# A graph network in one kernel: self products moved into the counting stage, one-hots made twice, and another schedule in four edge stages

### What is the reference?

```python
# block 0: relations
xr = einsum('nd,rde->rne', x, W_rel); msg = xr[edge_type, src] + b_rel[edge_type]
agg = segment_sum(msg, dst)
xs = einsum('nd,tde->tne', x, W_self)            # the "self products"
h = relu(xs[node_type, arange(N)] + b_self[node_type] + agg)
# block 1, three layers
agg = segment_sum(x[src], dst) / max(cnt, 1)
h = layernorm(agg @ W_l[i].T + x @ W_r[i].T + b[i]) * ln_g[i] + ln_b[i]; x = relu(h) + x
# block 2, four layers
m = relu(x[src] + edge_attr @ We + be); agg = segment_sum(m, dst)
h = ((1 + eps) * x + agg) @ W1 + b1; h = relu(batchnorm(h)); x = relu(h @ W2 + b2)
# block 3
h = (segment_sum(x[src], dst) / max(deg, 1)) @ W_l + b + x @ W_r; h = h * sigmoid(h)
```

### Which lines change?

The self products of the first node type (20 groups of three) are put between the tiles of the counting stage, from tile 20 on, one group every three tiles; ScalarE takes them out of one bank. So the first gathered buffers lose four places in `work`. One-hots of the edge targets: before, nine of 21 groups of four tiles were kept aside in DRAM during the edge stage of the relations, three at its end, and nine made again in the mean layers; now 18 are made again there and stored from SyncE's queue. In the edge layers the queue has 16 buffers: the first 16 rest tiles, and every other one after them, are filled ahead (23 in place of 15), and VectorE adds the term to 6 tiles in place of 14. The fills are spread over the stretch between two edge stages. The split of W2 moves from the edge stage to behind the first transposes; node rows plus `be` are made by VectorE out of the banks, not by GpSimd; the W1 products start before the last two transposes, high parts first; scatters run four tiles behind.

```diff
-GA = 12
+GA = 8
-QR = 10
+QR = 16
-LAG = 3
-EARLY = 10
+LAG = 4
+SET_T, SET_G, SET_W1, SET_W2 = 5, 8, 10, 14
+SET_AT = (3, 6)
-SETS = (TL + 1) // 2
-ADDS = TL // 2
+SETS = QR + (TL - QR + 1) // 2
+ADDS = TL - SETS
-KEPT = 9
-MADE = [KEPT * i // NL1 for i in range(NL1 + 1)]
+AGAIN = ((0, 3, 6, 9), (9, 11, 14, 15), (15, 18))
-FILL_AT = [0] + [6 + j * 62 // 14 for j in range(1, NREL * NT)]
+FIRST_FILL, FILL_STEP = 20, 3
+FILL_AT = [-1] * NT + [21 + j * 48 // 9 for j in range((NREL - 1) * NT)]
...
+        def prefilled(k):
+            return k < QR or (k - QR) % 2 == 0
... # gpsimd
-                    gp.wait_ge(c_used, min(i // 5, NCF + NCL - 1))
+                    gp.wait_ge(c_used, min((i + 1) // 4, NCF + NCL - 1))
-                if k % 2 == 0:
-                    gp.wait_ge(q_set, SETS * l + k // 2 + 1)
+                if prefilled(k):
+                    gp.wait_ge(q_set, SETS * l + sets(k))
                     gp.indirect_dma_start(Q[k % QR][:, :], None, xb_d, row, compute_op=ALU.add)\
                         .then_inc(q_in[k % QR], 16)
... # tensor, counting; the same call stands in the loop over rest tiles
+            def first_fill(t):
+                j, late = divmod(t - FIRST_FILL, FILL_STEP)
+                if not late and 0 <= j < NT * KT:
+                    if j == 0:
+                        pe.wait_ge(rec_rows, 1)
+                        pe.wait_ge(rec_low, 1)
+                    fill(j)
             for g in range(NCF):
                 pe.wait_ge(cnt_made, g + 1)
                 for k in range(CG):
                     t = g * CG + k
+                    first_fill(t)
... # tensor, before the edge stage of the relations
-            pe.wait_ge(rec_rows, 1)
-            pe.wait_ge(rec_low, 1)
-            for done in range(KT):
-                fill(done)
-            done += 1
+            done = NT * KT
... # tensor, edge layers
-                for n in range(NT):
-                    pe.wait_ge(g_made, l * NT + n + 1)
-                    transposes(n, H[0:R, n, :])
+                for n in range(3):
+                    g_transposes(n)
                 pe.wait_ge(w_split, wpieces(WJ_L2[l]))
                 for i, (o, h) in enumerate(HJOBS):
+                    if i == 1:
+                        g_transposes(3)
+                        g_transposes(4)
+                    for b in (HI, LO):
+                        if i == 0:
+                            pe.wait_ge(tr_out if b else tr_hi, TR_L2[l] + 3)
+                        if i == 2:
+                            pe.wait_ge(tr_out if b else tr_hi, TR_L2[l] + NT)
... # scalar, relations
-                if t % SK == SK - 1 and KEPT <= t // SK < NG - SR:
-                    s_store(t // SK)
... # scalar, edge layers
-                    if i in W2_HIGH:
-                        w_high(13 + 2 * l, W2_HIGH.index(i))
+                    if i in SET_AT:
+                        queue_set(l, SET_W2 + SET_AT.index(i))
+                if l < NL2 - 1:
+                    for k in range(SET_T):
+                        act.wait_ge(z_made, l * TE + STEP[TF + QR + k] + 1)
+                        queue_set(l + 1, k)
+                for n in range(3):
+                    tr_high(GBANK[n], GT, n, TR_L2[l] + n + 1)
+                w_highs(13 + 2 * l)
+                if l < NL2 - 1:
+                    for k in range(SET_T, SET_G):
+                        queue_set(l + 1, k)
... # vector, mean layers (in several places)
+            onehots_again(AGAIN[0][0], AGAIN[0][1])
... # vector, edge layers
-                    if i in W2_LOW:
-                        w_low(13 + 2 * l, W2_LOW.index(i))
-                for n in range(NT + 2):
-                    if n < NT:
-                        g_tile(n)
-                    if n >= 2:
-                        tr_low(n - 2, GT, n - 2, TR_L2[l] + n - 1)
+                for n in range(3):
+                    g_tile(n)
+                for n in range(3):
+                    tr_low(GBANK[n], GT, n, TR_L2[l] + n + 1)
+                for n in range(3, NT):
+                    g_tile(n)
+                for k in range(KT):
+                    w_low(13 + 2 * l, k)
+                    if k >= 2:
+                        tr_low(GBANK[k + 1], GT, k + 1, TR_L2[l] + k + 2)
...
+                        v.scalar_tensor_tensor(out=H[0:R, n, :], in0=ps[0:R, n, :], scalar=0.0, in1=BEB[0:R, :],
+                                               op0=ALU.max, op1=ALU.add).then_inc(xb_made, 1)
```

More of the change, by code:

```diff
@@ L44 @@
 MR = 4
-QR = 10
+QR = 16
+QL = 10
 NREC = 4
@@ L219, in build @@
         L0 = L1.bitcast(F32)
-        Q = [at(l_at, TF * P * 4 + 2048 * i, f"queued{i}", [P, D]) for i in range(QR)]
-        BEB = at(l_at, TF * P * 4 + 2048 * QR, "be_rows", [P, D])
-        WEB = at(l_at, TF * P * 4 + 2048 * (QR + 1), "we_rows", [P, D])
+        Q = [at(l_at, TF * P * 4 + 2048 * i, f"queued{i}", [P, D]) for i in range(QL)]
+        Q += [at(a_at, APAD * 4 + 2048 * i, f"queued{QL + i}", [P, D]) for i in range(QR - QL)]
+        BEB = at(l_at, TF * P * 4 + 2048 * QL, "be_rows", [P, D])
+        WEB = at(l_at, TF * P * 4 + 2048 * (QL + 1), "we_rows", [P, D])
         SS = at(l_at, 0, "onehot_src_b", [P, 2, CG, P], BF16)
@@ L231, in build @@
         G = [W[0][:, i // KT, i % KT, :].bitcast(F32) for i in range(2 * KT)] + G
-        G = [at(h_at, 2048 * (i + 1), f"first_gathered{i}", [P, D]) for i in range(NT - 1)] + G
         assert len(G) == GA + GR and 2048 * (GR - 21 - GX) <= APAD * 4
-        assert AHEAD * 4096 <= 4 * CG * P and MR * 4096 <= g_off and g_off + 2048 * 13 <= 52224 and TF * P * 4 + 2048 * (QR + 2) <= 52224
+        assert AHEAD * 4096 <= 4 * CG * P and MR * 4096 <= g_off and g_off + 2048 * 13 <= 52224 and TF * P * 4 + 2048 * (QL + 2) <= 52224
+        assert 2048 * (QR - QL) <= APAD * 4
         OHL = at(l_at, 0, "slot_low", [EP, 2, SG, P], F32R)
@@ L445, in arrival, with landed, sets, adds @@
             return i // 2 if i < GA else GA // 2 + (i - GA) % GR
+        def landed(i):
+            return 32 if i < GA else 16 * ((i - GA) // GR + 1)
+        def prefilled(k):
+            return k < QR or (k - QR) % 2 == 0
+        def sets(k):
+            return sum(prefilled(j) for j in range(k + 1))
+        def adds(k):
+            return k + 1 - sets(k)
         def queue_landed(l, k):
@@ L487, in node_rows, with again_store @@
                         sp.dma_start(xb_d[n * R + lo:n * R + hi, :], H[lo:hi, n, :]).then_inc(xb_out, 16)
+            def again_store(first, last):
+                for g in range(first, last):
+                    sp.wait_ge(s0_made, NG + g + 1)
+                    sp.dma_start(s_d[:, SK * g:SK * g + SK, :], S[:, g % SR, :, :].bitcast(F32)).then_inc(s_out[g % SR], 16)
             for t, d in ((e_src, src), (e_dst, dst), (e_typ, etype), (e_w, ew)):
@@ L550, in _ @@
             bias_load(2, B1 + 2)
+            again_store(AGAIN[1][0], AGAIN[1][1])
             w_load(11)
+            again_store(AGAIN[1][1], AGAIN[1][3])
             w_load(12)
@@ L582, in _ @@
                     s_load(l, g)
+                if l < NL2 - 1:
+                    sp.wait_ge(q_set, SETS * (l + 1))
+                    sp.wait_ge(q_add, ADDS * (l + 1))
+                    web_load(l + 1)
                 w_load(14 + 2 * l)
@@ L655, in queue_rows @@
                 else:
-                    if k >= QR:
-                        gp.wait_ge(z_made, l * TE + STEP[TF + k - QR] + 1)
+                    gp.wait_ge(z_made, l * TE + STEP[TF + k - QR] + 1)
                     gp.indirect_dma_start(Q[k % QR][:, :], None, xb_d, row).then_inc(q_in[k % QR], 16)
+            gp.wait_ge(beb_in, 16)
+            for n in range(NT):
+                gp.wait_ge(x_made, XM_L3 - NT + n + 1)
+                gp.tensor_tensor(H[0:R, n, :], X[0:R, n, :], BEB[0:R, :], ALU.add).then_inc(xb_made, 1)
             for l in range(NL2):
-                gp.wait_ge(beb_in, 16 * (l + 1))
-                for n in range(NT):
[L663 to L667, removed]
                 gp.wait_ge(xb_out, 32 * NT * (l + 1))
@@ L771, in _, with fill @@
                 zeros(b)
+            def fill(j):
+                i, k = divmod(j, KT)
+                t, n = divmod(i, NT)
+                if k == 0:
+                    if n == 0:
+                        pe.wait_ge(w_split, wpieces(NREL + t))
+                    if t == 0 and n:
+                        pe.wait_ge(self_out, n)
+                    elif i == NT:
+                        pe.wait_ge(deg_made, 1)
+                    elif t:
+                        pe.wait_ge(self_out, max(i - 2, NT))
+                for a, b in THREE:
+                    mm = pe.matmul(ps[0:R, FBANK[i % 3] if t else 7, :], XT[:, a, k, n * R:(n + 1) * R],
+                                   W[(NREL + t) % 2][:, b, k, :],
+                                   start=k == 0 and (a, b) == THREE[0], stop=k == KT - 1 and (a, b) == THREE[-1])
+                if k == KT - 1:
```

(62 more changed lines are left out.)

52 lines of the change are left out of this document (21 added, 31 removed).

### What did one profiled run look like?

One profiled execution on the slowest core, in us unless ns is written; L12 is line 12 of the kernel. 1 busy time (PEld: TensorE's weight loads), 2 busy tenths in 40 slices (PEclk: granted clock), 3 DMA queues, 4 the chain that ended last, 5 costly groups with the idle time before them and its releaser, 6 DMA issues.

```text
span 931.7 us, 13338 instructions
## 1 busy us (share of the span) xinstructions
PE 827.4 (89%) x3565; PEld 595.4 (64%) x3565; DVE 707.8 (76%) x1269; ACT 519.3 (56%) x992; POOL 276.4 (30%) x245
## 2 busy tenths in 40 slices
PE   2979889899879999959999999999999999999896
PEld 1667445677557778746567665676656766668664
DVE  7997846699776868677986679876799758987635
ACT  2277102566564423336885568755677557774656
POOL 3000477475000000024550255402654035530000
PEclk9889756999979999989999999999999999999998
DMA  5323277488162220327782197822888138870101
GB/s 114 111 69 92 82 205 247 132 286 281 52 246 85 62 80 22 126 73 197 167 204 76 50 233 175 201 71 67 232 181 216 35 104 201 181 188 1 45 1 56
DMA packets 59287, 122.22 MB, mean 131 GB/s; under 512 B 9096, under 2 KB 22698, under 8 KB 59221
## 3 DMA queue, kind: packets, MB, share of 16 engines
q0 software_dynamic: 20048, 52.18, 23.5%
q1 hardware_dynamic: 36581, 64.56, 23.0%
q10 hardware_dynamic: 2592, 4.61, 1.3%
HBM read 105.60 MB, written 15.73 MB: 130 GB/s over the span
## 4 chain that ended last, share of the span: by engine, by line
PE 71%; DVE 16%; ACT 7%; issue 4%; DMA 1%; ACTq 0%; SPq 0%; DVEq 0%
PE ps L1010 15%; PE ps L685 11%; PE ps L987 10%; PE ps L1026 6%; PE ps L1042 6%; PE ps L811 5%; PE ps L877 3%; PE ps L934 3%; PE ps L790 3%; DVE z_parts L1889 2%; PE ps L677 2%; ACT slot_recs L1104 2%; PE ps L779 2%; DVE w L1410 1%; DVE st L1689 1%
## 5 line engine op out<-in xcount | busy, mean ns | idle before, releaser
L1010 PE MATMUL ps<-z_parts,onehot_dst 128*125 128x512 f32 x664 | 205.7, 414 | 7.2 <-DVE z_parts L1889 3.3
L1889 DVE SCALAR_TENSOR_TENSOR z_parts<-ps,z_parts 128x512 fp32r<-128x512 f32 x216 | 147.7, 687 | 43.2 <-ACT z_parts L1315 42.2
L685 PE MATMUL ps<-w,xT 128*125 128x512 f32 x660 | 172.0, 414 | 5.1 <-DVE w L1410 5.1
L1315 ACT ACTIVATE z_parts<-ps 128x512 fp32r<-128x512 f32 x216 | 128.9, 598 | 80.9 <-PE ps L987 80.6
L987 PE MATMUL ps<-x_parts,gather_lhs 128*128 x432 | 141.9, 413 | 19.1 <-DVE x_parts L1856 9.8
L1010 PEld LDWEIGHTS ps<-z_parts,onehot_dst 128*125 128x125 f32 x664 | 109.7, 185 | 75.2 <-issue 57.1
L685 PEld LDWEIGHTS ps<-w,xT 128*125 128x125 f32 x660 | 127.5, 197 | 37.0 <-issue 6.8
L653 POOL DMA_INDIRECT queued<-node_rows,srci x60 | 96.2, 1603 | 91.8 <-ACT queued L1262 75.7
L667 POOL TENSOR_TENSOR work<-x_cur,be_rows 125x512 f32<-125x512 f32 x20 | 25.7, 1289 | 311.9 <-ACT x_cur L1073 181.7
L987 PEld LDWEIGHTS ps<-x_parts,gather_lhs 128*128 128x128 f32 x432 | 79.7, 191 | 52.6 <-issue 36.7
L1889 DVE SCALAR_TENSOR_TENSOR z_parts<-queued,z_parts 128x512 fp32r<-128x512 f32 x116 | 79.4, 684 | 5.6 <-ACT z_parts L1315 4.9
(11 more groups left out here) (284 smaller groups left out, 1165.8 us busy)
## 6 DMA issues: line engine op xcount, KB each, us to landing
w_stage<-in_weights SPq DMA_DIRECT2D x88, 256.0 KB, 4.2
onehot_dst<-onehot_rows SPq DMA_DIRECT2D x80, 250.0 KB, 3.8
onehot_rows<-onehot_dst ACTq DMA_DIRECT2D x18, 250.0 KB, 3.5
gather_lhs<-edge_src_rows SPq DMA_DIRECT2D x8, 432.0 KB, 7.5
node_rows<-work SPq DMA_DIRECT2D x20, 160.0 KB, 1.9
queued<-node_rows,srci POOLq DMA_INDIRECT x116, 5.3
node_rows<-work SPq DMA_DIRECT2D x20, 90.0 KB, 2.0
rel_rows<-rel_rows_out SPq DMA_DIRECT2D x10, 160.0 KB, 1.9
```

The costliest lines, as they stand in the source:

```text
L685: mm = pe.matmul(ps[0:R, bank, :], lt[:, a, k, n * R:(n + 1) * R], w[:, b, k, :], start=first and k == 0 and (a, b) == THREE[0], stop=last ...
L1010: mm = pe.matmul(ps[0:R, d, :], S[:, j // SK % SR, j % SK, :], Z[:, g % ZR, a, :], start=False, stop=False, skip_group_check=True)
L1315: nc.scalar.activation(Z[:, g % ZR, HI, :], of, ACT.Relu).then_inc(z_hi, 1)
L1889: v.scalar_tensor_tensor(out=Z[:, g % ZR, LO, :], in0=of, scalar=0.0, in1=Z[:, g % ZR, HI, :].bitcast(F32), op0=ALU.max, op1=ALU.subtract) ...
```

### How fast was the old version?

| what | us |
|---|---|
| median of 3 executions | 932.24 (930.87 to 932.25) |
| the profiled execution | 933.5 (span 931.7) |
| TensorE busy (PE) | 827.4, 89% |
| VectorE busy (DVE) | 707.8, 76% |
| ScalarE busy (ACT) | 519.3, 56% |
| GpSimd busy (POOL) | 276.4, 30% |
| chain that ended last | TensorE 71%, VectorE 16%, ScalarE 7% |

### What happened to the run time?

New time over old: 0.9777, so faster.

The changed kernel takes 912.77 us (median of 10 executions, 908.72 to 915.7) against 933.97 us for the kernel before, timed beside it: ratio 0.9777, 95% interval 0.9754 to 0.9801, about 21 us faster. The spans of the profiled executions are 908.8 and 931.7 us, 22.9 us apart.

The account below looks back on a forecast made before the run. The prediction took TensorE, slowed by VectorE as likely partner, to bound the edge stages. Its terms, -20 - 6 - 12 + 9 + 3 = -26 us, were cut to -23, giving 909 us, range 892 to 927.

Parts of the forecast that it names:

- gathers that share the DMA engines: Whole kernel: the summed gain of 26 us was cut to 23 us because gathers share the DMA engines.
- 12 VectorE passes fewer would give 5 us a layer: Edge stages: taking out 8 adds and 4 weight passes gives 5 us back per layer, 20 us over four.
- the sum of VectorE's passes, 69.4 us: Edge layer: about 101 VectorE passes of 687 ns, against 274 TensorE products at 232 ns, 63.7 us.
- cover more latency: Edge stages: scatters four tiles behind cover more latency; no separate size given.
- lie mostly outside the stage: Edge layers: ScalarE's eight more fills lie mostly outside the edge stage; no cost given.
- The 6 us for the stretches between the stages: Stretches between edge stages: products starting before the last transposes save 1.5 us each, 6 us in all.
- The 9 us that the self products were to cost in the counting: Counting stage: the 60 self products moved there, at a granted clock of 0.54, lose 9 us.
- forecast 12 us shorter: Edge stage of the relations: 60 self products (14 us) leave, VectorE's 80.7 us then limits, 12 us back.
- nine more one-hot passes: Mean layers: nine passes at about 0.69 us add 6 us on VectorE, of which 3 us show.
- a busy TensorE was not at its pace: Edge-stage bulk: TensorE bounds, but products take 274 ns against 232 ns dense, hidden in waits shorter than the modelled matmul end.

### Why was the prediction right, and where it was right for the wrong reason?

The prediction said 909 us, 892 to 927; the change took 912.8 us. The direction and the size hold; the terms hold less well, and that their sum came near is in part luck. Against the forecast the counting came out 7.1 us better and the edge stages 3.0 us; the relations, the mean layers, the stretches behind the edge stages and two smaller parts came out 13.2 us worse; and 3 us had been taken off the sum for gathers that share the DMA engines.

**The main cause of the outcome is the lag: scatters four tiles behind, not three.** With that one number changed in the kernel before, the four edge stages went from 307.3 to 287.1 us and the kernel from 932.0 to 915.9 us; the whole change has 284.3 and 912.8 us. With everything else kept and the lag set back, the kernel took 926.9 us. A tile goes from its gather product over a ScalarE pass (597 ns) and a VectorE pass (689 ns) to its scatter, and in TensorE's program the products of later tiles stand behind that scatter, so TensorE waited for it. A fourth tile between the two fills that time: the idle ahead of the scatters' weight loads fell from 75.2 to 54.8 us by the lag alone, and to 48.3 us with the whole change. Of 332 scatters, 128 had their load start less than 0.45 us behind the VectorE pass that it waited for, after idle time; with the lag alone it was 51, with the whole change 17.

**That 12 VectorE passes fewer would give 5 us a layer named the wrong cause.** The prediction took VectorE for the engine that holds TensorE back in the edge stages. The layers gained 5.8 us each in the edge stages (23.0 in four), so the size was near. But with eight adds per layer put back on VectorE the kernel got faster, 897.0 against 912.8 us, with VectorE busy 95% of the second stage from 20 us on (eight fills and eight accumulating gathers per layer went with the trade); and with the weight passes put back into the stage the stages kept their length (283.5 against 284.3 us). At a lag of three, taking both out of the stages was worth 4.1 us in four layers. The step that failed is the sum of VectorE's passes, 69.4 us, set against TensorE's products, 63.7 us: two engines near their sums can run side by side, and what was missing was the distance between hand-off and return. The half sentence that scatters four behind "cover more latency" held the cause and got no number.

**The price of taking the adds away was set too low.** The prediction took 3 us off its sum for gathers that share the DMA engines, and nothing for the fills; with 14 adds a layer again, the kernel was 15.8 us faster. An add that VectorE no longer does is a fill on ScalarE, which writes edge weight times `We` into the buffer ahead (713 ns), and a gather that adds to the buffer. GpSimd issues such a gather in 1573 ns, where a plain one took 1044 ns before, and the 32 more of them took some 20 us more of the 16 DMA engines. That ScalarE's eight more fills "lie mostly outside the stage" was so, but they lie on the chain there: between the layer norms of the last mean layer, and ahead of the splits behind the edge stages. Putting 14 adds back brought 7.5 us in the stages, 5.0 us behind them, and 3.1 us ahead of the first, of which 2.6 us in the last mean layer.

**The 6 us for the stretches between the stages, which start their products before the last transposes, didn't come.** The first W1 products do start sooner, 4.2 us behind the last scatter's close, not 5.75, but the four stretches sum to 80.3 us, where they took 80.4. In the last layer, which has no fills for a next one, the stretch is 18.8 us against 19.8: the order is worth 1 us. In the others five ScalarE fills wait for a new row of `We` and stand ahead of the splits that the W1 products need, and in two of them the first twelve products ran at the lower clock, 3.3 us and not 1.96. With three fills there in place of five, all four stretches took 18.8 us. Moved behind the first W1 product, the fills left one stretch at 18.9 us, but the kernel at 912.3 us: the clock was at the lower level at the start of two W1 runs, and the fills then delayed the batch norm.

**The 9 us that the self products were to cost in the counting, at a clock of 0.54, were too many.** The counting grew by 1.9 us, from 49.9 to 51.8 us, with 60 more products of 512 columns, and its granted clock rose from 0.56 to 0.93: between small products TensorE had been idle for 10.2 of 49.9 us, and with the long ones it was for 7.3 of 51.8 us. The clock there was 0.55 or 0.56 in the two kernels without these products and 0.92 or 0.93 in the six with them; no run moves them alone. That activity releases a throttle is stated by the Trainium skill, "TensorE: Matmul & The Clock Gate", section "What's actually happening": the default state is the throttled one. This trace agrees, 0.56 against 0.93. The relations, forecast 12 us shorter, got 9.8 us shorter, with VectorE busy 87.0 of their 99.2 us.

**The mean layers lost 6.8 us, not 3.** The prediction counted nine more one-hot passes on VectorE there, 6 us of which 3 show. The first layer lost 4.4 us up to the first product of the next, with a weight transfer of 4.64 us on the chain that the kernel before hadn't. SyncE issued nothing for 7 us ahead of these loads (285.0 to 292.0 us), and they start when VectorE splits the weights whose buffers they need, 38.8 us behind the layer's first transpose, where it was 32.5. In the changed program this split stands behind the counts' low parts and behind six one-hot passes, where it had stood ahead of both; that this is why it came late follows from the order of the program and wasn't tried. The last layer lost 2.6 us to the fills: it took 38.3 us before and in both runs with 15 fills, and 40.8 to 41.0 us in all four with 23. The prediction's sum had neither the late split nor these fills.

**That a busy TensorE was not at its pace was read rightly.** Its busy share of the second edge stage from 20 us on is 97% before and 99% after, while a product went from 272 to 243 ns. The Trainium skill says so of matmul busy time in "Perfetto Trace Analysis", section "Identifying the Most-Contended Engine", and names as better measures the share of peak FLOPs and the busy share of weight loads. The trace agrees: the weight loads' share was 61% before, 73% after.

### What carries over to other kernels?

When an engine hands work through two others and takes it back in a fixed order, price the distance between hand-off and return before the passes: here one more tile in flight was worth 20 us of 307, and eight passes fewer per layer, with what they were traded for, less than nothing. Work moved off a busy engine lands somewhere, so price it there too, by its own rows: a pass of 742 ns on VectorE that hid in the stage became a fill on the chain and 0.6 to 0.7 us of all DMA engines. And look at the place of the moved work in its engine's order: a pass that waits for a late transfer holds up all that stands behind it.

### What did the runs show of the hardware that was not expected?

An indirect gather that adds to its target is dearer than a plain one of the same bytes: 1573 ns of GpSimd's issue against 1044 ns, 64 more packets (2,048 for 32), and 0.6 to 0.7 us more of all 16 engines.

With long products between small ones TensorE's granted clock in the counting was 0.93 and not 0.56, and 60 of them made it only 1.9 us longer. Behind a short pause the same twelve products took 1.96 us in one layer and 3.4 us in another of one execution, so a gain of 1 us behind such a pause can be lost again to the clock.
